# One of eight expert weights of a gated two-layer block multiplied in fp32 without being split

## The edit

Expert 3 of layer 1 is no longer split. ScalarE writes its scaled input as fp32 into `XSW`, VectorE writes no low part of it, none of the three engines splits its weights, and TensorE multiplies the landed unit in fp32, as it does with the base unit. The place of the unit comes free when TensorE has read it, and no longer when its low part has been made. The units behind it in the order of splitting move up by two halves in the ring of four slots.

```diff
+WHOLE = 3
+SPLIT = [u for u in UNITS if u[:3] in ("f1e", "f2b", "f2e", "m1e", "m2e") and u != f"f1e{WHOLE}"]
...
+        XSW = cut(work, 0, KT, TOK)
...
             for e in range(E):
                 for b in range(B):
-                    act.mul(XS[0][:, e, :, b * NQ:(b + 1) * NQ], xT[:, :, b * NQ:(b + 1) * NQ], gmix[:, b, e:e + 1])\
+                    xs = XSW if e == WHOLE else XS[0][:, e]
+                    act.mul(xs[:, :, b * NQ:(b + 1) * NQ], xT[:, :, b * NQ:(b + 1) * NQ], gmix[:, b, e:e + 1])\
                         .then_inc(ev("xh_ready"), 1)
-                if e >= 2:
+                if e >= 2 and e != WHOLE:
                     keep_w_hi(f"f1e{e}")
...
-                for b in range(B):
+                for b in range(B if e != WHOLE else 0):
...
-                if e >= 2:
+                if e >= 2 and e != WHOLE:
                     keep_w_lo(f"f1e{e}")
...
             for e in range(E):
-                pe.wait_ge(ev("xl_ready"), B * (e + 1))
+                if e == WHOLE:
+                    u = f"f1e{e}"
+                    w = unit(u).rearrange("p (k n) -> p k n", k=KT)
+                    need(u)
+                    pe.wait_ge(ev("xh_ready"), B * (e + 1))
+                    for k in range(KT):
+                        for hf in range(2):
+                            mm = pe.matmul(bank(4 + hf), XSW[:, k, :], w[:, k, hf * 512:(hf + 1) * 512],
+                                           start=False, stop=False)
+                    mm.then_inc(ev("units_used"), 1)
+                    continue
+                pe.wait_ge(ev("xl_ready"), B * (e + (e < WHOLE)))
```

More of the change, by code:

```diff
@@ L52 @@
          + [f"m1e{e}" for e in range(E)] + [f"m2e{e}" for e in range(E)])
-SPLIT = [u for u in UNITS if u[:3] in ("f1e", "f2b", "f2e", "m1e", "m2e")]
+WHOLE = 3
+SPLIT = [u for u in UNITS if u[:3] in ("f1e", "f2b", "f2e", "m1e", "m2e") and u != f"f1e{WHOLE}"]
 RELEASE = {u: n + 1 for n, u in enumerate([u for u in UNITS if u not in SPLIT])}
```

## The computation

```python
g = (relu(x @ gate_w1.T + gate_b1) @ gate_w2.T + gate_b2).mean(axis=1)   # [B, 8]
mW1 = W1 + einsum('be,efh->bfh', g, TW1)      # TW1: 8 x 1024 x 256
mW2 = W2 + einsum('be,ehf->bhf', g, TW2)      # TW2: 8 x 256 x 1024
u = gelu(einsum('bsh,bfh->bsf', x, mW1) + mb1[:, None, :])
out = einsum('bsf,bhf->bsh', u, mW2) + mb2[:, None, :]
```

## Baseline

| what | before |
|---|---|
| time, median of 3 runs | 470.25 us (469.62 to 470.93) |
| the profiled execution | 472.51 us, of which the span is 470.7 us |
| granted TensorE clock, mean of the span | 1.0 |
| TensorE matmul busy | 450.5 us, 96% |
| VectorE busy | 259.7 us, 55% |
| ScalarE busy | 242.6 us, 52% |
| GpSimd busy | 125.6 us, 27% |
| DMA | 62.65 MB, mean 133 GB/s |

### One profiled run, no edit

The page is one execution under the profiler, slowest core; times in us unless marked ns, Lnnn a source line. Parts: engine busy times, 40 slices in busy tenths (PEclk is TensorE's granted clock), DMA queues, the critical chain, the costliest instruction groups (busy, mean ns, idle before and its releaser), DMA issues.

```text
span 470.7 us, 8524 instructions
## 1 busy us (share of the span) xinstructions
PE 450.5 (96%) x3504; PEld 386.5 (82%) x3504; DVE 259.7 (55%) x459; ACT 242.6 (52%) x441; POOL 125.6 (27%) x115
## 2 busy tenths in 40 slices
PE   8999899999999999999987989999999999999997
PEld 7788889999897989899966667898666679778797
DVE  2556323245426232232045798894777766469996
ACT  2567324165445343242113786681888765347872
POOL 1110000002000500000021385895930000019795
PEclk9999999999999999999999999999999999999999
DMA  8916400004300020000039999999000029264000
GB/s 283 398 54 239 179 2 1 0 1 159 111 0 1 13 89 1 1 1 1 1 130 426 350 271 293 420 397 394 11 1 1 2 102 425 101 267 180 0 2 13
DMA packets 13191, 62.65 MB, mean 133 GB/s; under 512 B 1365, under 2 KB 3813, under 8 KB 7392
## 3 DMA queue, kind: packets, MB, share of 16 engines
q1 hardware_dynamic: 11072, 54.31, 30.9%
q0 software_dynamic: 2080, 7.80, 4.6%
HBM read 61.97 MB, written 0.13 MB: 132 GB/s over the span
## 4 chain that ended last, share of the span: by engine, by line
PE 73%; DVE 9%; ACT 5%; POOL 5%; DMA 4%; issue 3%; DVEq 0%; ACTq 0%; POOLq 0%
PE W L1586 20%; PE W L1542 15%; PE W L1745 5%; PE W L1815 4%; POOL w_lo L549 4%; PE W L1869 4%; PE W L1914 3%; DMA arena<-units_dram 3%; PE W L1559 3%; DVE w_lo L983 2%; PE W L1932 2%; PE W L1608 2%; PE W L1465 2%; DVE acts L1153 1%; PE W L1494 1%
## 5 line engine op out<-in xcount | busy, mean ns | idle before, releaser
L1586 PE MATMUL W<-probs_turned_hi,ctx_split_hi 128*128 128x256 f32 x256 | 72.8, 285 | 2.5 <-issue 2.5
L1586 PE MATMUL W<-probs_turned_hi,ctx_split_lo 128*128 128x256 f32 x256 | 72.4, 283 | 0.0
L1586 PE MATMUL W<-probs_turned_lo,ctx_split_hi 128*128 128x256 f32 x256 | 72.4, 283 | 0.0
L1020 DVE TENSOR_TENSOR probs_turned_lo<-W,probs_turned_hi 128x512 fp32r<-128x512 f32 x32 | 20.6, 686 | 64.9 <-ACT probs_turned_hi L690 64.9
L1586 PEld LDWEIGHTS W<-probs_turned_hi,ctx_split_hi 128*128 128x128 f32 x256 | 49.1, 192 | 3.8 <-issue 3.3
L549 POOL TENSOR_TENSOR w_lo<-arena,w_hi 128x320 fp32r<-128x320 f32 x32 | 42.9, 1353 | 30.6 <-ACT w_hi L631 30.4
L558 POOL TENSOR_TENSOR small<-small,const 128x1 f32<-128x1 f32 (+2 forms) x10 | 7.0, 698 | 162.6 <-DVE small L1093 75.2
L983 DVE TENSOR_TENSOR w_lo<-arena,w_hi 128x704 fp32r<-128x704 f32 (+1 forms) x36 | 45.4, 1294 | 7.6 <-ACT w_hi L631 7.3
L1586 PEld LDWEIGHTS W<-probs_turned_lo,ctx_split_hi 128*128 128x128 f32 x256 | 49.1, 192 | 0.2
L1586 PEld LDWEIGHTS W<-probs_turned_hi,ctx_split_lo 128*128 128x128 f32 x256 | 49.1, 192 | 0.0
L709 ACT ACTIVATE pbuf<-W,small 128x1024 f32<-128x1024 f32 x16 | 17.9, 1116 | 59.6 <-DVE small L1040 59.6
(11 more groups left out here) (400 smaller groups left out, 910.2 us busy)
## 6 DMA issues: line engine op xcount, KB each, us to landing
arena<-units_dram SPq DMA_DIRECT2D x22, 1024.0 KB, 12.0
ctxmem<-units_dram SPq DMA_DIRECT2D x16, 1024.0 KB, 14.7
fixed<-units_dram SPq DMA_DIRECT2D x6, 1024.0 KB, 6.4
pbuf<-ctx_dram POOLq DMA_DIRECT2D x4, 512.0 KB, 4.7
ctxmem<-ctxT_dram SPq DMA_DIRECT2D x8, 256.0 KB, 12.9
ctxmem<-ctx_dram SPq DMA_DIRECT2D x2, 1024.0 KB, 17.4
scr<-ctx_dram POOLq DMA_DIRECT2D x3, 512.0 KB, 4.1
vecs<-vectors_dram POOLq DMA_DIRECT2D x1, 1040.0 KB, 7.6
```

What stands on the lines that cost most here:

```text
L1020: dve.tensor_tensor(PT[1][at], bank(4 + c).rearrange("p (t m) -> p t m", t=4), f32(PT[0][at]), ALU.subtract).then_inc(ev("pl_sb"), 1)
L1586: mm = pe.matmul(ps, CXN[a][:, t, c * P:(c + 1) * P], PT[z][:, t, :], start=(t == 0 and n == 0), stop=(t == KEYT - 1 and n == 2))
```

## Forecast, written ahead of the run

The prediction took VectorE to bound layer 1 and the landing of layer 2's third unit to bind behind it: 3.4 us gained, 3.4 us waited, 470.3 us, with a range of 468.7 to 472.2 us.

## Timing with the edit

New time over old: 0.9964, so close to no change.

| what | before | after |
|---|---|---|
| time, median | 470.49 us (22 runs, 469.35 to 474.1) | 468.8 us (22 runs, 467.38 to 475.45) |
| ratio of the times | | 0.9964, 95% interval 0.9951 to 0.9976 |
| the profiled execution, its span | 472.51 us, 470.7 us | 469.11 us, 467.3 us |
| granted TensorE clock, mean of the span | 1.0 | 0.996 |
| VectorE, ScalarE, GpSimd busy | 259.7, 242.6, 125.6 us | 256.2, 240.2, 123.5 us |

What follows compares the result with a forecast made beforehand.

Steps and rivals of the forecast that it cites:

- VectorE sets the pace of layer 1: Layer 1: VectorE makes low input and low weights back to back, 1.22 + 2.36 us per expert, while TensorE waits.
- The whole expert fits on TensorE: Layer 1: four fp32 products, 3.8 us, replace twelve split ones while VectorE works on expert 4; layer ends 3.4 us sooner.
- The third unit of layer 2 lands when it did: Start of layer 2: landing stays at 295.43, TensorE resumes at 298.2, its idle time grows from 1.1 to about 4.5 us.
- the forecast wait: Before layer 2's third unit: TensorE waits 3.4 us more, using up the 3.4 us gained in layer 1.
- The way to the slower side: Layer 2: 4.5 us gap drops clock to 1.2 GHz, about 1.7 us lost, 472.0 us; chance 0.21 for slower by over 0.3%.
- the likeliest case: Whole kernel: 3.4 us gained in layer 1, 3.4 us waited before layer 2's third unit, 470.3 us; 0.67 for within 0.3%.
- the other way: Layer 2: third unit lands earlier, up to 3.4 us kept, 466.9 us; chance 0.12 for faster by over 0.3%.

## Afterwards

### Why the prediction was right on what bounds layer 1 and wrong on what usually binds behind it

**The main cause of the measured 1.7 us (468.8 against 470.49 us, ratio 0.9964).** With one expert of layer 1 left whole, VectorE has 3.5 us less to do (busy 256.2 us against 259.7) in a layer whose pace it set, and the layer ends 2.0 us sooner (22.70 us instead of 24.69 us from its first product to the first activation). Most of this goes through to the end of the second layer, because the kernel before usually did not stand for the next weights, so the time saved there is not waited away. Three runs show it. With TensorE multiplying the expert whole, but the splitting kept on the other engines and waited for, nothing was gained (ratio 1.0003, layer 1 24.66 us). With half of the context loads moved behind two more weight units, so that the third unit of layer 2 landed early, the kernel before did not move (0.9995, 0.9971 to 1.002) and the changed kernel kept its gain (0.9961, 0.9936 to 0.9986); the stage from the first product of layer 1 to the end of layer 2 took 57.46 us and 55.51 us, 1.95 us less.

**VectorE sets the pace of layer 1, 1.22 + 2.36 us per expert.** Right. The chain of waits of the kernel before is VectorE's there, and relieving TensorE of three of the four whole products gave nearly the expected size: 24.69 - 21.52 = 3.2 us. The two lengths add up to 3.6 us; the forecast went on with 3.4 without saying why, and 1.15 + 2.29 = 3.4 us is what the two take in the chain.

**The whole expert fits on TensorE while VectorE works on the next, so layer 1 ends 3.4 us sooner.** Wrong in size: 2.0 us. The expert's four fp32 products were priced well, 3.8 us forecast and 3.43 us in the chain, but the twelve split products that they replaced take only 2.75 us, and TensorE did not have the room for the saving of VectorE and the 0.7 us more together. After the change it has next to no gap in layer 1, and ScalarE waits 3.05 us for it to free a slot of the ring. The bound went from VectorE to TensorE halfway: with 1.2 us of VectorE's work put back, layer 1 stayed at 22.68 us, and with three of the four whole products left out it took 21.52 us. The Trainium skill, page "FP8 and Floating Point Precision", section "TensorE Precision Notes", says that true fp32 takes four passes through the array; the trace agrees roughly, with 3.43 / 4 = 0.86 us for 512 columns against 2.75 / 12 = 0.23 us for one of the split products, 3.7 times as long.

**The third unit of layer 2 lands when it did, TensorE resumes at 298.2 us, and its idle time grows to 4.5 us.** This is the step that failed. It took one execution's landing for the kernel's. The queue was full and the change moved no byte, and both were read rightly; but a full queue does not move the same bytes in the same time. The unit landed 31.99 us after layer 1's first product in the trace of before and 28.60 in that of after, and this was not the change's doing: with the splitting kept, in a kernel whose layer 1 took as long as before, it landed at 28.6 us too. Over the eight traces with the loads in their old order it landed between 28.3 and 33.0 us, in six of them by 30.0. The stage of the kernel before needs 57.4 us when nothing is waited for and took 27.0 us from the landing in its profile, so only a landing later than 30.4 us holds it up; then TensorE's wait would grow by what layer 1 saves, as forecast, and by this sum nothing of the gain would be left; no trace of the changed kernel alone has so late a landing. The profiled execution of before took 472.51 us, more than all but two of the 22 times of its kernel. Of the 3.3 us by which it was longer than that with the splitting kept (469.24 us), 1.7 us are start-up and 1.5 us the stage with its late landing, so the wait was that execution's and not the kernel's. In the changed kernel, whose stage needs only 55.6 us, a landing later than 28.6 us already holds it up: in its second trace the unit landed at 30.02 us, TensorE waited 1.1 us, and the stage took 56.96 us instead of 55.64. So a part of the forecast wait is real there.

**The way to the slower side: a gap of 4.5 us may make the clock fall.** It did not set the median, but it exists. In one execution of the changed kernel with 1.2 us of VectorE's work put back, the unit landed at 33.04 us, TensorE stood 4.11 us, its granted clock went from 1.00 through 0.86 to 0.50, that is from 2.4 to 1.2 GHz, and stayed there for six microseconds; the stage took 28.39 us behind the landing instead of 27.0, so 1.4 us were lost, 1.7 forecast. The Trainium skill, page "TensorE: Matmul & The Clock Gate", Part 1, "What's actually happening", describes this as the gate's idle state, which activity lifts; the trace agrees in both directions, with 0.96 in the stretch from 304 us on.

**The time.** 470.3 us forecast for the likeliest case, 468.8 measured. That the unit might land earlier was named as the other way, at 466.9 us, but only 0.12 was given to a kernel faster by over 0.3%. The two errors had opposite signs: the landing was taken as binding and usually is not in the kernel before, and without it the forecast's own 3.4 us of layer 1 would have given 470.5 - 3.4 = 467.1 us, too low by 1.7 us. Of this, 3.4 - 2.0 = 1.4 us were not saved in layer 1, and 1.2 of them come back with three of the whole products left out; what landings later than 28.6 us take can account for the rest, which no run separates from scatter. That the measured time lies inside the range, 468.7 to 472.2 us, is owed in part to these errors working against each other. How large the gain is stays open to some degree: the same pair of kernels measured again gave 0.999 (0.9963 to 1.0017).

### What to carry to other kernels

Before a wait for a landing is taken as fixed, compare the profiled execution's own time with the others of the same kernel. Where it is among the longest, the wait may be that execution's and not the kernel's, and a second trace tells: here start-up made half of the excess and the late landing the other half. Taking work off the engine that sets the pace is worth at most the distance to the next engine: here 3.2 us could be saved with TensorE relieved, and 2.0 with TensorE's 0.7 us more work. A gain of a third of a per cent needs more than one trace on each side, split into start-up, the stage itself and the rest. Here the stage's length repeated within 0.15 us whenever neither the landing nor the clock interfered.

### What the runs showed of the hardware

The same 4 MB of context and three units of 1 MB in a full queue took from run to run times that differ by over 4 us (the unit behind them landed 28.3 to 33.0 us after the same product). What makes the difference was not tried. It built up along the whole way: in the same 24 us of the layer the queue moved a mean of 279 GB/s in one trace and 296 GB/s in the other.

The granted clock can fall where the profile shows no gap of TensorE. In the trace of the changed kernel it was 0.79 at 324 to 326 us and 0.50 at 326 to 328 us, with TensorE busy by the profile throughout, at the start in products of 32 rows and 64 columns; in the trace of before the same products kept 1.00. The tail of the kernel from the end of the stage took 467.3 - 317.48 = 149.8 us there and 470.7 - 322.39 = 148.3 us in the trace of before. With one product of expert 3 left, seven of ten executions had a mean clock below 1.0; where it fell in them was not seen.
